# One-hots of the filled tiles on ScalarE, and another order of the tables between two graph layers

## What was changed

Between the layers, ScalarE turns the source columns to 16 bits and issues their store ahead of the last two quads' h; the low table follows behind them in other memory with a semaphore of its own, and the pass table is made before the slots' columns are copied. In the passes, VectorE no longer makes `hot_low`: ScalarE does, in two pairs of tiles, in each quad three instructions of 128x256 (Abs for a pair in quads 0 and 2, Relu for it in quads 1 and 3), and the low table is loaded in two halves. The clips share one semaphore.

```diff
@@ between the layers, ScalarE
                     act.wait_ge(slots_in, 16)
                     nc.scalar.activation(src_h, by_slot[:, :, 0:P], ACT.Copy).then_inc(halves_made, 1)
+                    act.wait_ge(halves_made, 1)
+                    act.dma_start(src_tab.rearrange("(g p) c -> p g c", p=P), src_h).then_inc(halves_stored, 16)
+
+                def halve_lows():
+
                     nc.scalar.activation(low_h, by_slot[:, ST // P:(ST + FT) // P, P:2 * P], ACT.Copy).then_inc(halves_made, 1)
                     act.wait_ge(halves_made, 2)
-                    act.dma_start(src_tab.rearrange("(g p) c -> p g c", p=P), src_h).then_inc(halves_stored, 16)
-                    act.dma_start(low_tab.rearrange("(g p) c -> p g c", p=P), low_h).then_inc(halves_stored, 16)
+                    act.dma_start(low_tab.rearrange("(g p) c -> p g c", p=P), low_h).then_inc(low_stored, 16)
...
-                                                   REST_PAIR: lambda: act.wait_ge(norm_ready, norms_before + 2)})
-                halve_slots()
+                                                   REST_PAIR: lambda: act.wait_ge(norm_ready, norms_before + 2)},
+                            before_last=halve_slots)
+                halve_lows()
+                passes_in_order()
                 for n, (to, bank) in enumerate((*dst_banks, *src_banks)):
                     if n == len(dst_banks):
-                        act.wait_ge(halves_stored, 16 * 2)
+                        act.wait_ge(halves_stored, 16)
                     act.wait_ge(slots_turned, n + 1)
                     nc.scalar.activation(to, bank[:, 0:to.shape[1]], ACT.Copy)
-                passes_in_order()
+                act.wait_ge(low_stored, 16)
@@ the passes, VectorE
-                def hots_of_low(i):
-
-                    v.wait_ge(low_in, (i + 1) * 16)
-                    v.wait_ge(fill_done, i * QUAD)
-                    for w in range(WINDOWS):
-                        last = nc.vector.tensor_scalar(hot_low[:, w, :], from_low, lanes[:, w:w + 1], None, ALU.is_equal)
-                    last.then_inc(hot_low_ready, 1)
...
                     one_hot(i if u < 2 else i + 1, (u + 2) % QUADS)
-                    if u == 2:
-                        hots_of_low(i + 1)
                     scores(i, u)
@@ the passes, ScalarE
+                def low_distances(i, pair):
+
+                    act.wait_ge(low_in[pair], i * 16 + 16)
+                    if not (isinstance(i, int) and i == 0):
+                        act.wait_ge(fill_done, i * QUAD - QUAD + pair * 2 + 2)
+                    part = slice(pair * 2 * P, (pair + 1) * 2 * P)
+                    for w in range(WINDOWS):
+                        last = nc.scalar.activation(hot_low[:, w, part], from_low[:, part], ACT.Abs, bias=lanes[:, w:w + 1])
+                    last.then_inc(low_off, 1)
+
+                def hots_of_low(i, pair):
+
+                    act.wait_ge(low_off, i * 2 + pair + 1)
+                    part = slice(pair * 2 * P, (pair + 1) * 2 * P)
+                    for w in range(WINDOWS):
+                        last = nc.scalar.activation(hot_low[:, w, part], hot_low[:, w, part], ACT.Relu, bias=1.0, scale=-1.0)
+                    last.then_inc(hot_low_ready, 1)
+                    load_low(act, i + 1, pair)
...
-                act.wait_ge(hot_low_ready, 1)
-                load_low(act, 1)
-                act.wait_ge(lane_set, 1)
+                act.wait_ge(lane_set, 2)
+                for pair in range(2):
+                    low_distances(0, pair)
+                    hots_of_low(0, pair)
                 for u in range(2):
                     distance(0, u)
                     hot_of_src(0, u)
@@ in each quad of a pass, ScalarE
                         if u == 2:
                             copy_filled(i, 1)
-
-                        act.wait_ge(clip_done[u], i + 1)
+                        if u % 2 == 0:
+                            low_distances(i + 1, u // 2)
+                        else:
+                            hots_of_low(i + 1, u // 2)
+
+                        act.wait_ge(clip_done, i * QUADS + u + 1)
                         nc.scalar.activation(exps, attc[:, u % 2, :], ACT.Exp, scale=0.25).then_inc(w_ready[u], 1)
@@ the passes, TensorE
-                    if k == 0:
-                        pe.wait_ge(hot_low_ready, i + 1)
+                    if k % 2 == 0:
+                        pe.wait_ge(hot_low_ready, i * 2 + 1 + k // 2)
```

More of the change, by code:

```diff
@@ L904, in build @@
             flat_slots = by_slot[:, :, :].rearrange("p g c -> p (g c)")
-            halves = src_t[:, 0:ST].bitcast(F16)
-            src_h = halves[:, 0:ST + FT].rearrange("p (g c) -> p g c", c=P)
-            low_h = halves[:, ST + FT:ST + 2 * FT].rearrange("p (g c) -> p g c", c=P)
+            assert FT // 2 <= (NT - NB) * D
+            src_h = src_t[:, 0:(ST + FT) // 2].bitcast(F16).rearrange("p (g c) -> p g c", c=P)
+            low_h = x[:, NB:NT, :].rearrange("p j d -> p (j d)")[:, 0:FT // 2].bitcast(F16).rearrange("p (g c) -> p g c", c=P)
             in_quads = lambda t: t.rearrange("p (s k d) -> p s k d", s=2, k=QUAD)
@@ L934, in build @@
                 sem("scattered"), sem("slots_in"), sem("slots_turned"), sem("tables_in"))
-            halves_made, halves_stored = sem("halves_made"), sem("halves_stored")
+            halves_made, halves_stored, low_stored = sem("halves_made"), sem("halves_stored"), sem("low_stored")
             half, rest = slice(0, HALF_QUADS * QUAD), slice(HALF_QUADS * QUAD, NT)
@@ L1316, in build @@
             prod_done, clip_done, w_ready, msg_ready, sum_done, acc_done = (
-                per_quad("prod_done"), per_quad("clip_done"), per_quad("w_ready"), per_quad("msg_ready"),
+                per_quad("prod_done"), sem("clip_done"), per_quad("w_ready"), per_quad("msg_ready"),
                 per_quad("sum_done"), per_quad("acc_done"))
@@ L1320, in build @@
             tile_added = sem("tile_added")
-            low_in, hot_low_ready, fill_done, filled = (
-                sem("low_in"), sem("hot_low_ready"), sem("fill_done"), sem("filled"))
+            low_in, low_off, hot_low_ready, fill_done, filled = (
+                [sem(f"low_in{n}") for n in range(2)], sem("low_off"), sem("hot_low_ready"), sem("fill_done"), sem("filled"))
             def of_pass(engine, i, part):
@@ L1332, in passes_of, with load_low @@
                 return loads(engine, passes_tab[0:1, 0:1], PASSES, 1)[0]
-            def load_low(engine, i):
-                lanes_of_quad = low_tab[ds(i * QUAD, QUAD), :].rearrange("k d -> (k d)")
-                engine.dma_start(from_low, lanes_of_quad.unsqueeze(0).to_broadcast([P, QUAD * P])).then_inc(low_in, 16)
+            def load_low(engine, i, pair):
+                lanes_of_pair = low_tab[ds(i * QUAD + 2 * pair, 2), :].rearrange("k d -> (k d)")
+                engine.dma_start(from_low[:, pair * 2 * P:(pair + 1) * 2 * P],
+                                 lanes_of_pair.unsqueeze(0).to_broadcast([P, 2 * P])).then_inc(low_in[pair], 16)
             @block.sync
@@ L1410, in clip @@
                     nc.vector.tensor_scalar(attc[:, u % 2, :], att, -40.0, 40.0, ALU.max, ALU.min)\
-                        .then_inc(clip_done[u], 1)
+                        .then_inc(clip_done, 1)
                 def values(i, u):
@@ L1472, in _ @@
                 nc.vector.tensor_scalar(minus_lane[:, :], lane[:, :], -1.0, -1.0, ALU.mult, ALU.add).then_inc(lane_set, 1)
+                nc.vector.tensor_scalar(lanes[:, :], iota[:, 0:WINDOWS], -float(P), lane[:, :], ALU.mult, ALU.subtract).then_inc(lane_set, 1)
                 then(nc.vector.tensor_copy(columns_from_1, iota[:, 1:P + 1]))
[L1474 to L1478, removed]
                 one_hot(0, 0)
@@ L1511, in _ @@
                     add_sums(end, 3, k, buckets[QUAD + k])
-                v.wait_ge(low_in, (end + 3) * 16)
-                v.nop(nofuse=True)
             @block.scalar
@@ L1546, in hot_of_src @@
                                          bias=1.0, scale=-1.0).then_inc(hotT_ready[u], 1)
-                load_low(act, 0)
+                def low_distances(i, pair):
[14 more added lines that the diff above has]
+                for pair in range(2):
+                    load_low(act, 0, pair)
                 for u in range(QUADS - 1):
@@ L1575, in _ @@
                         distance(i if u < 1 else i + 1, (u + 3) % QUADS)
-                        if u == QUADS - 1:
-                            act.wait_ge(hot_low_ready, i + 2)
-                            load_low(act, i + 2)
                     copy_filled(i + 1, 0)
+                passes = passes_of(mybir.EngineType.Activation)
+                for pair in range(2):
+                    wait_positive(act, low_in[pair], passes * 16 + 32)
+                act.nop(nofuse=True)
             @block.tensor
```

## What the kernel has to compute

```python
src, tgt = h[rows], h[cols]                      # rows, cols: the two ends of each edge
q = (src @ Wq.T + bq).reshape(-1, 8, 16)
k = (tgt @ Wk.T + bk).reshape(-1, 8, 16)
v = (tgt @ Wv.T + bv).reshape(-1, 8, 16)
att = jnp.einsum('ehd,ehd->eh', q, k) / 4
w = jnp.exp(jnp.clip(att, -10.0, 10.0))
att_sum = segment_sum(w, rows, 6250)
out = segment_sum((w / (att_sum[rows] + 1e-8))[..., None] * v, rows, 6250)
out = layernorm(out + h) * gamma + beta
x = x + out
```

## The kernel as it stood

| | before |
|---|---|
| profiled execution, its own time | 2208.58 us |
| its span | 2206.9 us |
| VectorE (DVE) busy | 1861.9 us, 84% |
| TensorE (PE) busy | 1621.2 us, 73% |
| GpSimd (POOL) busy | 1495.3 us, 68% |
| ScalarE (ACT) busy | 1295.7 us, 59% |
| indirect DMAs of k and v (line 1364) | 648, 12 in a pass |
| ACT Abs of 128x128, f16, in the sort (line 775) | 831, mean 387 ns |
| ACT busy tenths in the slices of the passes | 4 |
| DVE busy tenths in the slices of the passes | 9 |

### Profiler output for the unedited kernel

The page is one execution under the profiler, slowest core; times in us unless marked ns, Lnnn a source line. Parts: engine busy times, 40 slices in busy tenths (PEclk is TensorE's granted clock), DMA queues, the critical chain, the costliest instruction groups (busy, mean ns, idle before and its releaser), DMA issues. The chain is left out here.

```text
span 2206.9 us, 44517 instructions
## 1 busy us (share of the span) xinstructions
PE 1621.2 (73%) x10081; PEld 1279.8 (58%) x10082; DVE 1861.9 (84%) x5001; ACT 1295.7 (59%) x3546; POOL 1495.3 (68%) x1570
## 2 busy tenths in 40 slices
PE   5524355887787787868877778888888888888880
PEld 4424343555554555545556567777777777777770
DVE  9998998967676787676686679999999999999996
ACT  8744446967677767677775544444444444444443
POOL 0067777777777777777773467777777777777756
PEclk8866667988898888989889889999999999999995
DMA  4031221111111111121110744445454454445443
GB/s 140 17 84 52 53 53 51 52 51 52 52 51 52 52 53 52 52 52 51 52 53 14 230 137 137 140 137 142 137 138 142 136 140 139 140 136 140 138 114 58
DMA packets 123938, 202.72 MB, mean 92 GB/s; under 512 B 34205, under 2 KB 85789, under 8 KB 123781
## 3 DMA queue, kind: packets, MB, share of 16 engines
q0 software_dynamic: 59984, 143.85, 23.4%
q1 hardware_dynamic: 54037, 50.75, 8.3%
q10 hardware_dynamic: 9888, 7.80, 1.7%
HBM read 183.20 MB, written 19.08 MB: 92 GB/s over the span
## 5 line engine op out<-in xcount | busy, mean ns | idle before, releaser
L303 POOL DMA_INDIRECT rows<-y_tab,idx x832 | 798.0, 959 | 308.2 <-issue 307.0
L1364 POOL DMA_INDIRECT x<-kv_tab,kv_idx x648 | 625.9, 966 | 263.0 <-issue 179.2
L783 ACT ACTIVATE sort_v<-sort_t,staged,minus 128x128 f16<-128x128 f16 x914 | 360.7, 480 | 115.0 <-PE ps_sort L875 113.3
L622 DVE TENSOR_SCALAR sort_v<-iota_h,staged 128x128 f16<-128x128 f16 x748 | 249.5, 334 | 162.4 <-PE ps_sort L875 161.9
L875 PE MATMUL ps_sort<-sort_hi,sort_v 128*128 128x496 f16 x1662 | 360.2, 374 | 0.1
L833 PE MATMUL ps_sum<-rows,hot 128*128 128x128 f32 x1664 | 254.3, 318 | 139.7 <-DMA rows<-y_tab,idx 97.1
L1614 PE MATMUL ps_kv<-kv_s,hot_low 128*128 x1314 | 325.8, 384 | 31.6 <-DVE hot_low L1388 30.9
L833 PEld LDWEIGHTS ps_sum<-rows,hot 128*128 128x128 f32 x1664 | 246.2, 233 | 152.9 <-issue 75.6
L1601 PE MATMUL ps_m<-msg,x 128*128 128x136 f32 x1728 | 251.6, 288 | 97.3 <-DVE msg L1416 96.7
L1601 PEld LDWEIGHTS ps_m<-msg,x 128*128 128x128 f32 x1728 | 214.5, 189 | 177.4 <-issue 177.4
L775 ACT ACTIVATE sort_t<-iota_h,minus 128x128 f16<-128x128 f16 x831 | 250.9, 387 | 104.1 <-DVE minus L614 104.1
(11 more groups left out here) (293 smaller groups left out, 2170.9 us busy)
## 6 DMA issues: line engine op xcount, KB each, us to landing
weights<-src_tab SPq DMA_DIRECT2D x219, 128.0 KB
rows<-y_tab,idx POOLq DMA_INDIRECT x832, 2.5
x<-kv_tab,kv_idx POOLq DMA_INDIRECT x648
weights<-low_tab ACTq DMA_DIRECT2D x56, 128.0 KB
kv_tab<-kv_s SPq DMA_DIRECT2D x12, 512.0 KB
x<-x_in SPq DMA_DIRECT2D x1, 3328.0 KB, 13.1
out<-x SPq DMA_DIRECT2D x12, 256.0 KB
out<-h POOLq DMA_DIRECT2D x12, 256.0 KB, 7.6
```

Of the source, the lines that this page charges most:

```text
L303: pool.indirect_dma_start(out=rows[:, k * SPAN + n, :], out_offset=None, in_=y_tab, in_offset=bass.IndirectOffsetOnAxis(ap=idx[:, k, n:n + ...
L622: nc.vector.tensor_scalar(sort_v2[:, k % 2, m, :], iota_h[:, 0:P], staged[:, LO, c:c + 1], staged[:, V2, c:c + 1], ALU.is_equal, ALU.mult)
L783: last = nc.scalar.activation(to[:, k % 2, m, :], sort_t[:, k % 2, m, :], ACT.Relu, bias=staged[:, v, c:c + 1], scale=minus[:, v, c:c + 1])
L1364: pool.indirect_dma_start(out=rows[:, u, k, :], out_offset=None, in_=kv_tab, in_offset=bass.IndirectOffsetOnAxis(ap=idx[:, u, k:k + 1], ax ...
```

## Forecast, written ahead of the run

GpSimd's issue of gathers was taken to bound the passes at 15.0 or 15.1 us. From 2205 us, 53 us for the passes and net 2 us around their start came off, giving 2150 us, range 2138 to 2168 us.

## Measured

The kernel now needs 1.7% less time.

The changed kernel takes 2166.62 us (median of 4 runs, 2165.42 to 2171.06), the kernel before 2204.06 us: a ratio of 0.9834, 95% interval 0.9817 to 0.9851. It is 37 us faster. The profiled execution took 2171.06 us, the slowest of the four; its span is 2169.4 us.

The account below looks back on a forecast made before the run.

Parts of the forecast that it names:

- VectorE no longer makes the filled tiles' one-hots: In the passes: taking these one-hots off VectorE frees 1.2 to 1.4 us a pass, of which not all comes back.
- A pass would go to 15.0 or 15.1 us: In the passes: each goes from 16.06 us to 15.0 or 15.1 us, over 54 passes 52 to 57 us.
- VectorE's own pace would be 14.7 us, with GpSimd at 15.0 us the bound: In the passes: four VectorE quads without one-hots take 14.7 us; GpSimd's 12 gathers at 1.25 us take 15.0 us.
- ScalarE would have room: In the passes: 12 new instructions add 6 us to at most 8.0 us, 14 of 15 us, with little delay.
- the strongest way to slower: In the passes: if 256 columns cost nearly what 512 do, ScalarE bounds at 16.7 us, kernel about 2240 us; slower 0.04.
- The block between the layers would give back 4 us and the passes' start cost 2 us: Between the layers, earlier store and pass table give back perhaps 4 us; the passes' start loses some 2 us; net 2 us.

## Review

### Why the prediction was right, and where it missed

The prediction was 2150 us, 2138 to 2168 us, faster; measured were 2166.62 us against 2204.06 us. Point by point:

- **The main cause of the measured gain: VectorE no longer makes the filled tiles' one-hots.** It was forecast so and held. VectorE set the pace of the passes and made them in 1.2 to 1.4 us of each; with them on ScalarE the mean pass went from 16.06 to 15.39 us, and the passes together from 874.1 to 839.6 us, 34.5 of the span's 37.5 us. Of these 37.5 us 1.5 us lie ahead of all changed code.
- **A pass would go to 15.0 or 15.1 us.** This step failed. Of 52 passes 28 took at most 15.1 us, but 16 took over 15.3 us, and the mean was 15.39 us. I took GpSimd's rate of issue for the only limit and left out how long the rows take to land. The change also split the low table's load and moved it, and one half was now issued some 0.5 us behind the last gather of quad 2, right behind the source table's load, which had moved towards that gather as well (0.29 us behind it and not 1.22 us). That gather's rows landed 3.65 us after its issue and at the longest 5.37 us, where it had been 2.53 and 3.75 us, and VectorE waited 14.0 us for gathers, 13.7 us of it in every fourth pass, where the landing took 4.69 us in the median; why every fourth stays open. With that one load issued a quad later, and all else as in the changed kernel, the landing took 2.78 us, the mean pass 15.00 us and the kernel 2150.37 us; with an eighth of the bytes in the low loads it took 2151.62 us. The Trainium skill, "DMA: Bandwidth & Descriptors", section "Issuing engines are not separate DMA queues", has it that transfers issued by ScalarE, SyncE and GpSimd run on the same 16 DMA engines and interleave; that GpSimd's gather landed after 3.65 us with ScalarE's load upon it and after 2.78 us with that load moved agrees with this.
- **VectorE's own pace would be 14.7 us, with GpSimd at 15.0 us the bound.** Half right. GpSimd's floor is 14.98 us as forecast (12 gathers at 0.95 + 0.30 us). But VectorE's own is 14.98 us too: with only nine gathers a pass, which leaves GpSimd ample time, a pass took 14.98 us. I had subtracted the one-hots' 1.2 us and not seen that the loop's branch and a register load of 596 ns ran beneath them; in the open they hold the first sum of quad 2 back by 0.27 us a pass, as the timeline has it. Since GpSimd stood at the same value, this cost the sum nothing.
- **ScalarE would have room.** Right: 497 and 400 ns for the Abs and the Relu of 128x256 (0.5 us was the estimate for either), and with a third of them left the kernel took 2166.91 us, the same. ScalarE was busy for 11.8 us of a pass, where 14 of 15 us were forecast. The forecast took half of a 512-column Abs of 706 ns to lie above the 387 ns of 128 columns, but half of it is 353 ns; a third of the way from 387 ns to 706 ns, where 256 columns lie, is 493 ns. So the strongest way to slower, ScalarE as the bound, did not come. Its sum had also put ScalarE's old work at 8.7 us a pass, where the forecast itself had at most 8.0 us and the trace of before has 7.6 us; with 8.0 us it comes to 16.0 us, a pass as long as before.
- **The block between the layers would give back 4 us and the passes' start cost 2 us.** 3.6 and 2.8 us by the traces, net 0.8 us and not 2 us. The store's wait fell from 8.78 to 1.09 us, but ScalarE then idled 7.97 us up to the block's end. With the block put back as it was and the passes left changed the kernel took 2169.62 us, 3.0 us more, in runs that overlap with the changed kernel's: this part is not told apart from nothing with certainty.

With the low load moved off the gather the kernel took 2150.37 us, so the sum lacked one term, some 16 us. The measured 2166.62 us lie 1.4 us below the upper end of the range, and no term of the forecast stood for late landings: that the range held was in part luck.

### What to carry to other kernels

Work taken off the pacing engine can uncover what was hidden under it; here it was three things: the next engine's rate, the landing time of transfers that used to have slack, and the sequencer's own loads. Before such a change, list for each buffer the time from its last transfer's issue to its first use (here 5.19 us, then 4.49 us, against a landing of 2.5 us), and what else will be issued in that time. When a helper's load moves with its code, look at where it now falls among the transfers that are waited for: one load of 64 KB a quad later was worth 16 us of 2167 us, for no work saved.

### What the runs showed of the hardware

- Small loads put off the landing of a gather of 128 rows of 1 KB that was issued just ahead of them, while the DMA engines were only 52% busy on average (from 1300 to 2100 us). With the next load issued 1.1 us or more behind it the gather landed after 2.4 to 2.7 us (medians); with a broadcast load of 128 KB (the source table's) 0.3 to 0.7 us behind it, after 3.50 us; with that and one of 64 KB (half the low table) behind it, after 3.65 us in the median and up to 5.37 us. The longest came in every fourth pass, and why isn't settled.
- An idle stretch of TensorE of 2.54 us, in a loop in which it is otherwise busy, was followed by a granted clock of 0.85 and then 0.58 in the next two stretches of 3 us; the same six weight loads took 2.25 us and not 1.17 us. So a late transfer cost more than its own lateness: 1.84 us became 3.1 us. It isn't so every time: of ten idle stretches of over 1.3 us four were followed by such a fall, one of 2.17 us wasn't.
- A gather held GpSimd for 1.15 us (median of 105) where it overlapped VectorE's one-hots (f16 in, f32 out), and for 0.95 us elsewhere (543). With the one-hots on ScalarE none of the 648 took over 1.0 us.
- VectorE and GpSimd ended at the same floor, 14.98 us a pass, for reasons that have nothing in common (nine gathers instead of twelve didn't change it). That the one was the bound couldn't have been read from the changed kernel's trace alone.
